# Strassen-style attention and gated feed-forward kernel: attention steps spread over more slots, another product order in the last stage, one multiply for four, and encoded w3 laid out by outer step

## The edit

1. **Attention set.** Its steps lie at slots 0, 1, 2, 4, 7, 8, 11, 12 after a (before 0, 1, 2, 3, 5, 6, 7, 8). Sets begin at 0, 7, 16, 25 of a frame of 35 slots (before every 9 slots).
2. **nm** makes one tensor_tensor with the reciprocal broadcast in place of four tensor_scalar.
3. **Weights of w1, w2, Wo.** The two casts of a unit move from slots 1 and 3 of the unit before to 4 and 5, the sums from 4, 4, 6, 7, 9 to 6, 7, 8, 9, 10 (w1, w2) and from 3, 5, 7, 9 to 5, 6, 7, 8 (Wo); their loads move along, 6 slots ahead.
4. **w3.** `a3` goes to 0, 7, 12, 13, 20, 21, 26 of every 28 slots (before every 4), `ec` to 0, 12, 26 of every 35 (before every 11.5); in stage C it moves from slots 9 and 11 of 14 to 11 and 13. The task `gt` moves from 9 to 11.
5. **Stage D.** Product order: the first two right blocks change places, and the last sub of an outer step has an order of its own (R blocks 1, 3, 0, 6, 5, 2, 4; before 0, 1, 6, 3, 5, 2, 4). The loads of the next outer step are R1, R3, R0 after products 1, 2, 3 (before R0, R1, R3 after 1, 2, 4). `ca` and `si` of outer step 4 go one slot later, `ml` and `xa` one slot later in all.
6. **d_w3p** is [4, 7, 128, 11, 896]: the load has one run of 9856 bytes per partition (before 11 of 896), the store 7 of 896 (before one of 6272).

```diff
-LBLK_D = (0, 1, 5, 2, 4, 6, 3)
-RBLK_D = (0, 1, 6, 3, 5, 2, 4)
-PBANK_D = (0, 1, 3, 2, 0, 2, 4)
+LBLK_D = ((1, 0, 5, 2, 4, 6, 3), (1, 2, 0, 5, 4, 6, 3))
+RBLK_D = ((1, 0, 6, 3, 5, 2, 4), (1, 3, 0, 6, 5, 2, 4))
+PBANK_D = ((1, 0, 3, 2, 0, 2, 4), (1, 2, 0, 3, 0, 2, 4))
...
-SET_SLOTS = 9
+FRAME = (0, 7, 16, 25)
+FRAME_SLOTS = 35
...
-            a = (1, 2) if single else (1, 3)
+            a = (1, 2) if single else ((1, 3) if units[ui][0] in "qkv" else (4, 5))
...
-                b = (2, 3, 4, 5) if single else (3, 5, 7, 9)
+                b = (2, 3, 4, 5) if single else ((3, 5, 7, 9) if units[ui][0] in "qkv" else (5, 6, 7, 8))
...
-                b = (4, 4, 6, 7, 9)
+                b = (6, 7, 8, 9, 10)
...
-            at = z0 + 5 + 4 * k
+            at = z0 + 28 * (k // 7) + (0, 7, 12, 13, 20, 21, 26)[k % 7]
...
-        self.gam3_at = z0 + 4 * 44 + 3
-        e0 = self.gam3_at + 18
+        self.gam3_at = z0 + 28 * 6 + 10
+        e0 = z0 + 28 * 7
         for k in range(44):
-            at = e0 + 23 * k // 2 if k < NPRE else 7 * self.o0 + 14 * ((k - NPRE) // 2) + 9 + 2 * ((k - NPRE) % 2)
+            at = e0 + 35 * (k // 3) + (0, 12, 26)[k % 3]
+            if k >= NPRE:
+                at = 7 * self.o0 + 14 * ((k - NPRE) // 2) + 11 + 2 * ((k - NPRE) % 2)
...
-            a = A0 + SET_SLOTS * i
+        sets = [A0 + FRAME_SLOTS * (i // 4) + FRAME[i % 4] for i in range(64)]
+        for i, a in enumerate(sets):
             pe[a].append(("S", i))
             dve[a + 1].append(("mx", i))
             act[a + 2].append(("ex", i))
-            dve[a + 3].append(("nm", i))
-            pe[a + 5].append(("T", i))
-            dve[a + 6].append(("tv", i))
-            pe[a + 7].append(("AV", i))
-            act[a + 8].append(("ao", i))
+            dve[a + 4].append(("nm", i))
+            pe[a + 7].append(("T", i))
+            dve[a + 8].append(("tv", i))
+            pe[a + 11].append(("AV", i))
+            act[a + 12].append(("ao", i))
...
-                late = 1 if s == 4 else 0
+                late = 2 if s == 4 else 0
...
-            sp.append((7 * n3 + 1, ("rl", k, 0)))
-            sp.append((7 * n3 + 2, ("rl", k, 1)))
-            sp.append((7 * n3 + 4, ("rl", k, 3)))
+            sp.append((7 * n3 + 1, ("rl", k, 1)))
+            sp.append((7 * n3 + 2, ("rl", k, 3)))
+            sp.append((7 * n3 + 3, ("rl", k, 0)))
...
-    d_w3p = nc.dram_tensor("d_w3p", [4, 128, 11, 7, 896], F8, kind="Internal").ap()
+    d_w3p = nc.dram_tensor("d_w3p", [4, 7, 128, 11, 896], F8, kind="Internal").ap()
...
-                            in_=d_w3p[m, :, :, LOUT[k], :]).then_inc(s_l8[n % 2], 16)
+                            in_=d_w3p[m, LOUT[k]]).then_inc(s_l8[n % 2], 16)
...
-                    e.dma_start(out=d_w3p[k // 11, :, k % 11, :, :], in_=we_of(k)[:]).then_inc(s_w3st, 16)
+                    e.dma_start(out=d_w3p[k // 11, :, :, k % 11, :].rearrange("l p o -> p l o"), in_=we_of(k)[:]).then_inc(s_w3st, 16)
...
-                    for g in range(4):
-                        m_ = e.tensor_scalar(out=eb[:, g, :], in0=eb[:, g, :], scalar1=rr[:, g:g + 1], scalar2=None,
-                                             op0=Alu.mult)
-                    m_.then_inc(s_nm, 1)
+                    e.tensor_tensor(out=eb[:], in0=eb[:], in1=rr[:].unsqueeze(2).broadcast_to([128, 4, 128]),
+                                    op=Alu.mult).then_inc(s_nm, 1)
```

More of the change, by code:

```diff
@@ L162, in fill @@
             pool[at + 6].append(("w3st", k))
-        A0 = 7 * self.gv0 + 12
-        for i in range(64):
-            a = A0 + SET_SLOTS * i
+        A0 = 7 * self.gv0 + 16
+        sets = [A0 + FRAME_SLOTS * (i // 4) + FRAME[i % 4] for i in range(64)]
+        for i, a in enumerate(sets):
             pe[a].append(("S", i))
@@ L191, in fill @@
         pool[7 * self.gv0 + 8].append(("kg", 0, 1))
-        i3 = (self.gam3_at - A0) // SET_SLOTS
-        at = A0 + SET_SLOTS * i3 + 8
-        self.gam3_set = i3 + 1
+        i3 = min(i for i in range(64) if sets[i] + 8 >= self.gam3_at)
+        at = sets[i3] + 8
+        self.gam3_set = i3
         dve[at].append(("gam", 1))
@@ L223, in fill @@
                     if s in QUAD:
[L224 to L227, removed]
+                        dve[min(m + a + late, end)].append(("ca", n, c))
+                        act[min(m + a + late, end)].append(("si", n, c))
+                        dve[min(m + a + late + 2, end)].append(("ml", n, c))
+                        pool[min(m + a + late + 2, end)].append(("xa", n, c))
         for k, z in ((2, 0), (3, 10)):
@@ L714, in product @@
             m = 7 * n + pos
-            if pos == 0 and n > 0:
-                e.wait_ge(s_snap, 3 * n)
-            elif pos == 1 and n > 0:
+            last_of_four = kind == "d" and j == 3
+            bank_no = PBANK_D[j == 3][pos] if kind == "d" else PBANK[pos]
+            if bank_no == 0 and pos < 4:
+                if n > 0:
+                    e.wait_ge(s_snap, 3 * n)
+            elif bank_no == 1 and n > 0:
                 e.wait_ge(s_cc, 5 * n - 4)
[L720 to L723, removed]
+            elif bank_no == 2 and pos < 4 and n > 0:
+                e.wait_ge(s_cc, 5 * n - 2)
+            elif bank_no == 3 and n > 0:
+                e.wait_ge(s_cc, 5 * n - 3)
             elif pos == 4:
-                e.wait_ge(s_snap, 3 * n + 1)
+                e.wait_ge(s_snap, 3 * n + (2 if last_of_four else 1))
             elif pos == 5:
-                e.wait_ge(s_snap, 3 * n + 2)
+                e.wait_ge(s_snap, 3 * n + (1 if last_of_four else 2))
             elif pos == 6 and n > 0:
@@ L745, in product @@
                         e.wait_ge(s_en, 4 * s + 4)
-                bank_no, nk = PBANK_D[pos], 11
+                nk = 11
             else:
@@ L776, in product @@
                 if kind == "d":
-                    lt = left[:, i, LBLK_D[pos], :]
-                    rt = right(s, RBLK_D[pos])[:, i, :]
+                    lt = left[:, i, LBLK_D[j == 3][pos], :]
+                    rt = right(s, RBLK_D[j == 3][pos])[:, i, :]
                 elif kind == "o":
@@ L949, in combine @@
             oc = [HSLOT[c] for c in range(4)] if kind in "gu" else range(4)
-            if pos == 1:
+            four = kind == "d" and j == 3
+            if pos == (2 if four else 1):
                 if n >= 2 and kind in "qkvo" and subs[n - 2][0] in "qkvo":
@@ L973, in combine @@
                         e.wait_ge(s_xa, ob_of[n - 2, 2] + 1)
-                e.wait_ge(s_p, 7 * n + 2)
-                e.wait_ge(s_snap, 3 * n + 1)
+                e.wait_ge(s_p, 7 * n + pos + 1)
+                e.wait_ge(s_snap, 3 * n + (2 if four else 1))
                 e.tensor_tensor(out=out[:, oc[0], :], in0=sn[0][:], in1=bank[1][:], op=Alu.add).then_inc(s_cc, 1)
@@ L1212, in snapshot @@
         def snapshot(n, pos):
-            if pos == 0:
+            kind, j, _, _ = subs[n]
+            first, second = ((2, 1) if j == 3 else (1, 3)) if kind == "d" else (0, 2)
+            if pos == first:
                 if n > 0:
                     e.wait_ge(s_cc, 5 * n - 4)
-                e.wait_ge(s_p, 7 * n + 1)
+                e.wait_ge(s_p, 7 * n + pos + 1)
                 e.copy(out=sn[0][:], in_=bank[0][:]).then_inc(s_snap, 1)
-            elif pos == (3 if subs[n][0] == "d" else 2):
+            elif pos == second:
                 if n > 0:
```

16 lines of the change are left out of this document (8 added, 8 removed).

## The program it belongs to

```python
xn = layernorm(x)                                   # 2048 features
q, k, v = xn @ Wq.T, xn @ Wk.T, xn @ Wv.T           # 16 heads of 128
# attention over the HEADS of one token: 16 x 16 scores per token
scores = einsum('bshd,bsgd->bshg', q, k) / sqrt(128)
out = einsum('bshg,bsgd->bshd', softmax(scores), v).reshape(B, S, E)
s = out @ Wo.T
# feed-forward with ternary weights: quantize(w) = clip(round(w / mean|w|), -1, 1)
x1, x2 = xn @ quantize(w1).T, xn @ quantize(w2).T   # 2048 -> 5632
g = silu((sigmoid(x1) * x2) @ quantize(w3).T)       # 5632 -> 2048
x = x + s * g
```

## The kernel as it stood

| | |
|---|---|
| runs | 3028.06, 3034.32, 3229.77 us; median 3034.32 |
| profiled execution | 3033.51 us, span 3032.0 us on core 1 (cores 2991.6 to 3032.0) |
| granted TensorE clock, mean | 0.937 of full on core 1, 0.937 to 0.944 over the cores |
| busy share of the span | TensorE 85%, VectorE 58%, ScalarE 43%, GpSimd 28% |
| bytes moved | 632 MB, 209 GB/s |
| chain that ended last | TensorE 39%, DMA 20%, VectorE 16%, issue 14%, ScalarE 6% |

### Its profile

How to read it: one execution, slowest core, us unless ns; L and a number is a source line. 1 busy time by engine, 2 the same in 40 slices (tenths; PEclk the granted TensorE clock), 3 DMA queues, 4 the chain that set the end, 5 groups by cost and what they waited for, 6 DMA issues and landing times.

```text
span 3032.0 us, 39120 instructions; the slowest of 8 cores (2991.6 to 3032.0 us)
## 1 busy us (share of the span) xinstructions
PE 2580.2 (85%) x11888; PEld 1147.4 (38%) x11888; DVE 1758.1 (58%) x2589; ACT 1290.2 (43%) x1915; POOL 853.1 (28%) x776
## 2 busy tenths in 40 slices
PE   4668999999898898888988888888968799799777
PEld 1223444444344344433433333434423343343233
DVE  5764343444455545767778666767666536435666
ACT  4314555565566575544554444555422211011112
POOL 4320011111133323342333333322411102334534
PEclk7889999999999999999999998999989999899899
DMA  8438999997577666566665666666667557546785
GB/s 141 97 124 259 325 313 318 305 321 251 177 245 247 234 226 215 180 193 182 182 200 179 179 179 190 188 174 189 210 199 204 180 168 220 176 143 215 212 240 159
DMA packets 164508, 632.25 MB, mean 209 GB/s; under 512 B 15568, under 2 KB 71504, under 8 KB 117712
## 3 DMA queue, kind: packets, MB, share of 16 engines
q1 hardware_dynamic: 111248, 453.36, 46.5%
q0 software_dynamic: 53056, 176.38, 21.5%
HBM read 503.66 MB, written 134.41 MB: 210 GB/s over the span
## 4 chain that ended last, share of the span: by engine, by line
PE 39%; DMA 20%; DVE 16%; issue 14%; ACT 6%; POOL 3%; DVEq 1%; SPq 1%; ACTq 0%; POOLq 0%
PE bank L785 36%; DMA wf<-w 5%; DMA wf<-wk 4%; DMA rb<-d_h 3%; ACT lbi L1209 2%; DMA wf<-wq 2%; DMA wf<-wv 2%; DVE lb L937 1%; DVE lb L910 1%; DVE rb L1149 1%; POOL xx L687 1%; DVE lb L931 1%; DVE we L1096 1%; DVE we L1100 1%; DVE sn L982 1%
## 5 line engine op out<-in xcount | busy, mean ns | idle before, releaser
L785 PE MATMUL bank<-xr,lb 128*128 128x512 f16 x7616 | 1757.6, 391 | 101.5 <-DVE lb L937 56.2
L785 PEld LDWEIGHTS bank<-xr,lb 128*128 128x128 bf16 x7616 | 753.2, 100 | 1022.1 <-issue 222.1
L785 PE MATMUL bank<-rb,l 128*128 128x512 f16 x2024 | 468.5, 394 | 67.5 <-DVE rb L1149 31.8
L1217 ACT COPY sn<-bank 128x512 f32<-128x512 f32 x180 | 105.2, 584 | 524.3 <-PE bank L785 519.5
L785 PEld LDWEIGHTS bank<-rb,l 128*128 128x128 fp8e4 x2024 | 202.1, 101 | 332.1 <-issue 113.9
L982 DVE TENSOR_TENSOR sn<-sn,bank 128x512 f32<-128x512 f32 x180 | 123.2, 684 | 290.4 <-ACT sn L1227 289.6
L785 PE MATMUL bank<-aop,lb 128*128 128x512 bf16 x896 | 206.7, 393 | 53.5 <-ACT sn L1227 36.9
L1222 ACT COPY sn<-bank 128x512 f32<-128x512 f32 x180 | 105.1, 584 | 303.7 <-PE bank L785 303.7
L1209 ACT ACTIVATE lbi<-wf,sml 128x2048 int16<-128x2048 f32 x88 | 176.5, 2006 | 28.6 <-DMA wf<-w 28.6
L1227 ACT COPY sn<-bank 128x512 f32<-128x512 f32 x180 | 104.8, 582 | 181.5 <-PE bank L785 181.2
L687 POOL TENSOR_TENSOR xx<-xx,ys 128x512 f32<-128x512 f32 x64 | 109.6, 1712 | 237.4 <-DVE ys L1168 235.9
(11 more groups left out here) (124 smaller groups left out, 3010.5 us busy)
## 6 DMA issues: line engine op xcount, KB each, us to landing
wf<-w SPq DMA_DIRECT2D x176, 1024.0 KB, 6.2
ab<-w SPq DMA_DIRECT2D x88, 1024.0 KB, 12.7
rb<-d_h SPq DMA_DIRECT2D x25, 1408.0 KB, 13.6
d_w3p<-we POOLq DMA_DIRECT2D x44, 784.0 KB, 6.6
l<-d_w3p SPq DMA_DIRECT2D x28, 1232.0 KB, 8.1
wf<-wq SPq DMA_DIRECT2D x24, 1024.0 KB, 9.8
d_h<-cbh POOLq DMA_DIRECT2D x44, 512.0 KB, 4.6
wf<-wk SPq DMA_DIRECT2D x16, 1024.0 KB, 13.6
```

Source lines behind the costliest of these rows:

```text
L785: m_ = e.matmul(out=bank[bank_no][:], lhsT=lt, rhs=rt, start=(i == 0 and pos not in (4, 5)), stop=(i == nk - 1), skip_group_check=True)
L1217: e.copy(out=sn[0][:], in_=bank[0][:]).then_inc(s_snap, 1)
```

## On the chip

Change in run time: -3.8%.

The changed kernel takes 2914.56 us (2911.01 to 2919.87), before 3034.32: ratio 0.9617, 95% interval 0.9575 to 0.9659. Forecast was 2863; the gain is 120 us in place of 170. In a later comparison on another chip the same kernel gave 0.9626 (0.9587 to 0.9666). In some executions of most kernels one die shows a lower granted clock and the time is some per cent longer, as in the 3229.77 us of before; such executions are left out of all ratios, and of all times from here on.

What follows compares the result with a forecast made beforehand. TensorE was taken as the bound, losing time to idle waits and the low clock that follows. From 3033.5 us, gains of 112 + 28 + 28 + 2 = 170 gave 2863 us, range 2785 to 2985.

Steps and rivals of the forecast that it cites:

- the forecast case: Whole kernel: gains of 112, 28, 28 and 2 us give 2863 us, within 2795 to 2920; chance 0.57.
- Part 1: Stage B attention set: wider steps leave 70 of 156.2 us of waits, 86 less idle times 1.31, gain 112 us.
- Part 2: Weight casts, sums and w3 tasks: no instruction added, 13 us of slack left before use, nothing counted.
- The third rival: Stage B weights: second half lands too late for a unit's first product; 4 us beyond slack gives 3095 us; chance 0.07.
- Part 3: Stage C: later ec takes 5.2 us off each of six load stalls; gain 28 us, ends -10 and 45.
- the ring: Stage C: load, cast, sums, load, ec, el through two buffers, about 14 slots (24.2 us), so some gain comes back.
- Part 4: Stage D: earlier rb loads take up to 4.75 us off each boundary; gain 28 us, ends -15 and 50.
- Part 5: d_w3p layout: longer l8 load runs gain 2 us at stage D's boundaries, ends 0 and 12; store cost 0.
- the fourth rival: d_w3p store: 896 runs land 5 us later and el waits, up to 72 us, giving 2935; chance 0.06.
- (a): Stage B: VectorE's and ScalarE's in-order queues stay the limit, only 30 us of waits go; 2964 to 2925 us; chance 0.22.
- (b): Attention's waits go, but bunched a3 and ec wait for loads and snapshots come as late; about 3015 us; chance 0.08.
- the 129 us that this list allowed: Stage B: the waits listed one by one exceed 3.46 us by only 27 of 156.2 us; the rest could go.

Runs made afterwards that it cites:

- the sets alone on: Kernel before with only the new attention slots (wider steps, frames of 35 slots): ratio 0.9662, stage B 1266.5 us.
- alone off: Changed kernel with only the attention slots of before restored: 3049.29 and 3049.69 us beside 3041.30 of before on the same chip, stage B 1396.7.

## Afterwards

### Why the prediction was right or wrong

The direction, the range and the forecast case's mechanism held: most of the gain is in stage B, from slots between the steps of a set, with the clock behind it. Of the 50 us between 170 and 120, 42 are what parts 3 to 5 promised for stages C and D and didn't give.

- **Part 1, 112 us: right in cause, 105, and in part by luck in size.** The runs with the sets alone on and alone off show the cause. That 70 us of the two waits would stay was nearly the 82.2 found. But the forecast took all idle time to fall by those 86 us, and it fell by 65, as snapshots are waited for 16 us more; and it priced 1 us of idle at 1.31, from 4928 matmuls in a stretch that holds 4823. With the right count the price is 250/173 = 1.44, and the low clock gave 33 us back where 26 were forecast. The two errors nearly cancel. Inside it, the multiply was mis-sized: 17 us of VectorE for 38, since the four old ones overlap and took 0.99 us a set, not 1.27; the price of the new one, 0.68, was right (0.693 at the median). It carries no visible time. By the tier rule of the Trainium skill (VectorE: DVE Perf Modes, The perf-mode tier table) the tensor_tensor is the slower form per element; here one of 512 elements, 50.4 us for all 64, still kept VectorE busy for less than the four of 128, 67.7 us.
- **Part 2, nothing: right in sum, wrong in reason.** I judged it by slack at the unit's first product. In fact the new slots cost 26 to 29 us where the sets are close together, with 29 us more of waits for VectorE's `tt` and `eb`; the wide sets take most of it up. The third rival, late weights, is absent: no wait for `lb` is among those of the changed stage B, and it is the new slots that keep it out, as the run with the sets alone has 13.0 us of it.
- **Part 3, 28 us: mis-sized, 14.5** (some 19 without the layout's share). The failed step is "3 slots, 5.2 us, come off each" with only a little coming back. I had named the ring as about as long as 14 slots and then given it 7 us; it is longer than 14 slots, so earlier slots mostly shift the wait to another snapshot. In the round below, all in the changed kernel, the last sum ends near 2143.8, the pair is issued at 2144.21 and 2146.16, and ScalarE has it at 2154.49 and 2161.13:

```profile
2142.61 1.22 DVE L943 TENSOR_TENSOR lb<-wf,lb 128x1024 bf16<-128x1024 f32 x1
...
2144.21 0.33 SPq L478 DMA_DIRECT2D wf<-w  x1
...
2146.16 1.13 SPq L478 DMA_DIRECT2D wf<-w  x1
2154.49 2.00 ACT L1271 ACTIVATE wfi<-wf,sml 128x2048 int16<-128x2048 f32 x1 [10.77 <-DMA wf<-w]
...
2161.13 2.00 ACT L1271 ACTIVATE wfi<-wf,sml 128x2048 int16<-128x2048 f32 x1 [4.65 <-DMA wf<-w]
...
2163.04 0.57 ACT L1224 COPY sn<-bank 128x512 f32<-128x512 f32 x1
...
2163.75 26.70 PE L791 MATMUL bank<-aop,lb 128*128 128x512 bf16 x110 [10.36 <-ACT sn L1224]
```

- **Part 4, 28 us: wrong, 1.3 with part 5's share.** Two steps failed. That an earlier issue takes up to 4.75 us off each boundary: the waits for the sums fell by 22 us, but those for the loads rose by 20 (medians over the cores), since the loads are held by the bytes that move beside them, as the run with short x, s and output transfers shows. The order alone gives between 0 and 11 us, by the means 5. And "the later `ml` lets VectorE not stand for `si`; it is within these ends": I priced only the wait that goes, not what the moved instructions stand in front of, 5 us of waits for snapshots.
- **Part 5, a gain of 2: wrong in sign.** The load lands earlier, in a median of 7.4 us for 8.4 with the old layout on another chip, but D has the same length with either. The rule of the Trainium skill (DMA: Bandwidth & Descriptors, Specifications), that 512 B and more go at line rate, agrees with the unchanged D. For the store it would give nothing lost either, and there the measurement decides: the shorter runs land 1 us later and cost 13 to 18 us over B and C where nothing else differs, a small form of the fourth rival (72 us by its price): 1 us later in landing, not 5, with `el` waiting 8 times in place of 5 (medians over the cores).
- **The other rivals.** (a), the backlog that follows, is partly true: 16 us of snapshot waits in B are new, but 74 us of waits for `tt` and `eb` went, not 30. (b) didn't happen in B.

### What to carry to other kernels

Where waits are short and come from backlog in queues that run in order, look at them one by one: slots between dependent steps take off waits shorter than the slack, and here 74 of the 129 us that this list allowed were gained. Look at all waits of the engine, not only those aimed at: in stage D the waits for sums went, and the same time came back as waits for loads. When a task is moved later, list what then stands behind it, for it may be a producer of the next round. Before counting an earlier issue as time, ask if the transfer waits for its turn or for bandwidth; a run with the bytes of its neighbours cut tells.

### What the runs showed of the hardware that I had not expected

A store in runs of 896 bytes per partition holds GpSimd 0.99 us where one of 6272 bytes holds it 0.56, and lands 1.0 us later at the median (7.4 against 6.4), with the longer instruction in it. A load of 128 KB into 128 partitions, in stage C's traffic, landed in a median of 7.0 us, against 10.0 of the 1 MB loads that it replaced, so cutting bytes of a load in that traffic cut a third of its landing only; the 1 MB loads of Wo in the same stage landed in 6.3. A tensor_tensor of 512 bf16 elements with a broadcast f32 operand took 0.693 us on VectorE at the median, as much as one of 512 f32 elements, 0.686; its mean is 0.787, as one in ten takes much longer, up to 2.3 us.
